# TensorE's work between the steps of a recurrence in other slots, with fewer waits, and one transfer for copies of x

## The edit

Other slots, other waits, one transfer.

The work of TensorE in a block stays the same, but for the matmuls of the convolution for k = 0, which are cut into halves j of the batch (conv_half: twice as many, half as wide). The first slot (s = 0) now holds one half group in place of a whole one, the last slot (s = 15), which was empty, holds drive(0, 3), and other work moves by a slot or so. The four waits ahead of a block's first step are gone; two of them stand behind that step in a new form. The wait for conv_ready[1], before behind the slot of step 10, stands behind that of step 7 and also takes the place of those for y_ready, tail_step and conv_ready[0]. The copies of x for both k come in one transfer, which waits for the matmuls of k = 1 to be done with the copies before it.

```diff
@@ -107,7 +107,7 @@
         x_now_in = sem("x_now_in")
         early_in = [[sem(f"early_in{n}{k}") for k in range(2)] for n in range(EARLY)]
         third_in = [sem(f"third_in{k}") for k in range(2)]
-        slot_in = [sem(f"slot_in{k}") for k in range(2)]
+        slot_in = sem("slot_in")
         stored = [sem(f"stored{r}") for r in range(OUT_RING)]
         cleared = sem("cleared")
         warmed = sem("warmed")
@@ -156,11 +156,12 @@
             def load_third(k):
                 sp.dma_start(third4[:, k, :, :, :].rearrange("p c j n -> p (c j n)"), x4[2, :, k]).then_inc(third_in[k], 16)
 
-            def load_slot(n, k):
+            def load_slots(n):
 
                 if n > 3:
-                    sp.wait_ge(conv_summed[k], n)
-                sp.dma_start(slots4[:, k, :, :, :].rearrange("p c j n -> p (c j n)"), x4[n, :, k]).then_inc(slot_in[k], 16)
+                    sp.wait_ge(conv_summed[1], n)
+                sp.dma_start(slots4[:, :, :, :, :].rearrange("p k c j n -> p (k c j n)"),
+                             x4[n].rearrange("p k n -> p (k n)")).then_inc(slot_in, 16)
 
             def load_x(n):
                 sp.dma_start(x_sb[:, :, :, n * JCOLS:(n + 1) * JCOLS],
@@ -186,8 +187,7 @@
             load_third(0)
             load_third(1)
             load_x(2)
-            load_slot(3, 0)
-            load_slot(3, 1)
+            load_slots(3)
             load_x_now(2)
             load_x(3)
             load_x(4)
@@ -195,12 +195,10 @@
                 if n >= 1:
                     store(2 * n - 1)
                 if n + 4 < BLOCKS:
-                    load_slot(n + 4, 0)
-                    load_slot(n + 4, 1)
+                    load_slots(n + 4)
                 if n + 4 == BLOCKS:
-                    for k in range(2):
-                        sp.wait_ge(conv_summed[k], BLOCKS)
-                        sp.sem_inc(slot_in[k], 16 * 3)
+                    sp.wait_ge(conv_summed[1], BLOCKS)
+                    sp.sem_inc(slot_in, 16 * 3)
                 if n + 5 < BLOCKS:
                     load_x(n + 5)
                 store(2 * n)
@@ -380,6 +378,16 @@
                                             src[:, k, q, :, first:first + JCOLS],
                                             start=g == 0, stop=g == 1, skip_group_check=True)
                 if g == 1:
+                    last.then_inc(conv_summed[k], 1)
+
+            def conv_half(to, src, k, j, g):
+
+                first = CHUNK * (1 - g)
+                for q in range(TILES):
+                    last = nc.tensor.matmul(to[q * Q:(q + 1) * Q, j, :], diag[:, g, k * TILES + q, :],
+                                            src[:, k, q, j, first:first + JCOLS],
+                                            start=g == 0, stop=g == 1, skip_group_check=True)
+                if j == 1 and g == 1:
                     last.then_inc(conv_summed[k], 1)
 
             def project(f, k):
@@ -485,10 +493,6 @@
 
             with pe.Fori(0, BLOCKS) as n:
                 for s in range(STEPS):
-                    if s == 0:
-                        for k in range(2):
-                            pe.wait_ge(slot_in[k], n * 16 + 16)
-                            pe.wait_ge(conv_read[k], n * 16 + 16)
                     pe.wait_ge(h_ready[0], n * 16 + (s + 1))
                     step(s, 0, 0)
                     pe.wait_ge(h_ready[1], n * 16 + (s + 1))
@@ -496,43 +500,43 @@
                     step(s, 1, 0)
                     step(s, 1, 1)
 
-                    if s < 4:
-                        conv_group(conv_ps[s // 2], slots4, s // 2, s % 2)
-                    if s == 4:
-                        pe.wait_ge(prefilled[1], n * 16 + 16)
+                    if s == 0:
+                        pe.wait_ge(slot_in, n * 16 + 16)
+                        pe.wait_ge(conv_read[1], n * 16 + 16)
+                        conv_half(conv_ps[0], slots4, 0, 0, 0)
+                    if s == 1:
+                        conv_half(conv_ps[0], slots4, 0, 0, 1)
+                        conv_half(conv_ps[0], slots4, 0, 1, 0)
+                    if s == 2:
+                        conv_half(conv_ps[0], slots4, 0, 1, 1)
+                    if s in (3, 4):
+                        conv_group(conv_ps[1], slots4, 1, s - 3)
+                    if s == 5:
                         pe.wait_ge(x1_ready, n * 16 + 16)
+                        pe.wait_ge(x_now_in, n * 16 + 16)
                         drive(1, 0)
-                    if s == 5:
+                    if s == 6:
                         drive(1, 1)
                         drive(1, 2)
-                    if s == 6:
+                    if s == 7:
                         drive(1, 3)
-                        pe.wait_ge(x_now_in, n * 16 + 16)
-                        pe.wait_ge(tail_step, n * TAIL + (TAIL + SCANNED_IN))
-                    if s == 7:
+                        pe.wait_ge(conv_ready[1], n * 16 + 48)
+                    if s in (8, 9):
+                        outputs(s - 8)
+                    if s == 10:
                         inputs(x_now[:, :, :, :], 0)
                         inputs(x_now[:, :, :, :], 1)
-                    if s == 8:
-                        pe.wait_ge(y_ready, n * 16 + 32)
-                        outputs(0)
-                    if s == 9:
-                        outputs(1)
-                    if s == 10:
-                        pe.wait_ge(conv_ready[0], n * 16 + 48)
-                        project(0, 0)
-                        pe.wait_ge(conv_ready[1], n * 16 + 48)
-                    if s == 11:
-                        project(0, 1)
-                        project(1, 0)
-                    if s == 12:
-                        project(1, 1)
+                    if s in (11, 12):
+                        project(s - 11, 0)
+                        project(s - 11, 1)
+                    if s == 13:
                         pe.wait_ge(prefilled[0], n * 16 + 32)
                         pe.wait_ge(x1_ready, n * 16 + 24)
-                    if s == 13:
                         drive(0, 0)
+                    if s == 14:
                         drive(0, 1)
-                    if s == 14:
                         drive(0, 2)
+                    if s == 15:
                         drive(0, 3)
 
 
@@ -770,14 +774,11 @@
                             if TAPS_AT[0][i] == s:
                                 tap(n + 3, i)
                     if n + 3 == BLOCKS and s == 8:
-                        for k in range(2):
-                            dve.wait_ge(conv_ready[k], 16 * BLOCKS)
-                            dve.sem_inc(conv_read[k], 16 * 2)
-                            dve.sem_inc(conv_ready[k], 16 * 2)
+                        dve.wait_ge(conv_ready[1], 16 * BLOCKS)
+                        dve.sem_inc(conv_read[1], 16 * 2)
                     if n + 2 == BLOCKS and s == 7:
                         dve.wait_ge(y_ready, 16 * BLOCKS)
-                        dve.sem_inc(tail_step, TAIL)
-                        dve.sem_inc(y_ready, 16)
+                        dve.sem_inc(conv_ready[1], 16 * 2)
                     if n + 1 == BLOCKS and s == 3:
                         dve.wait_ge(x1_ready, 8 * HALVES)
                         dve.sem_inc(x1_ready, 8)
```

## The program it belongs to

```python
def L0(x, conv_w, ...):                 # conv_w = cond[:, None, :], 16 taps
    conv = conv_b + sum(x_pad[:, k:k + L, :] * conv_w[k, 0] for k in range(K))
    proj = conv @ Wp + bp
    B_t, C_t = softplus(proj[..., :N]), tanh(proj[..., N:])
    u = x @ Ws + bs
    def step(state, inputs):
        u_t, b_t, c_t = inputs
        state = decay * state + dt * b_t * u_t
        return (state, c_t * state)
    ...
    return y @ Wo + bo

def L1(x, h0, Wx, Wh, b):               # h0 = cond
    xW = einsum('ntd,dh->nth', x, Wx) + b
    def step(h_prev, xw_t):
        h_next = tanh(h_prev @ Wh + xw_t)
        return (h_next, h_next)
    ...

x = x + L0(x, cond, ...)
x = x + L1(x, cond, ...)
```

## Baseline

| what | value |
|---|---|
| time, median of 3 (lowest to highest) | 226.23 us (225.35 to 226.44) |
| the profiled execution: its time, its span | 226.34 us, 224.6 us |
| mean granted TensorE clock | 0.983 of full |
| TensorE matmuls busy | 201.7 us (90%) |
| VectorE busy | 163.8 us (73%) |
| ScalarE busy | 131.9 us (59%) |
| Wh matmuls (L429) | 124.6 us busy, 8192 |
| tanh activations (L330) | 88.0 us busy, 512 of 184 ns |
| chain that ended last | TensorE 83%, DMA 6%, issue 6% |
| copies of x into slots4 | 26 transfers of 640 KB, 4.6 us to landing |

### One profiled run, no edit

One profiled execution on the slowest core, in us unless ns is written; L12 is line 12 of the kernel. 1 busy time (PEld: TensorE's weight loads), 2 busy tenths in 40 slices (PEclk: granted clock), 3 DMA queues, 4 the chain that ended last, 5 costly groups with the idle time before them and its releaser, 6 DMA issues.

```text
span 224.6 us, 24900 instructions
## 1 busy us (share of the span) xinstructions
PE 201.7 (90%) x11360; PEld 170.6 (76%) x11360; DVE 163.8 (73%) x477; ACT 131.9 (59%) x684; POOL 36.7 (16%) x93
## 2 busy tenths in 40 slices
PE   6789766698999999999999998999999999989994
PEld 6656455588787978787979787878878797878793
DVE  1584884498899898989898989889898989343100
ACT  2351533476767675757576766667676767575442
POOL 2000020111112112121212121211111211211111
PEclk9799988999999999999999999999999999999999
DMA  6999450174655656473728383837463011000000
GB/s 158 356 398 359 128 178 26 53 224 150 186 189 154 187 156 206 123 253 100 273 84 266 100 263 90 266 107 214 162 177 152 23 46 49 23 23 25 23 23 23
DMA packets 20150, 33.65 MB, mean 150 GB/s; under 512 B 1568, under 2 KB 14112, under 8 KB 20128
## 3 DMA queue, kind: packets, MB, share of 16 engines
q1 hardware_dynamic: 19536, 31.99, 45.0%
q10 hardware_dynamic: 592, 1.41, 2.0%
HBM read 29.20 MB, written 4.19 MB: 149 GB/s over the span
## 4 chain that ended last, share of the span: by engine, by line
PE 83%; issue 6%; DMA 6%; SPq 2%; ACT 1%; POOL 0%; POOLq 0%
PE psum L429 38%; PE psum L420 14%; PE psum L379 13%; PE psum L409 7%; PE psum L389 7%; DMA third<-in_x 6%; PE psum L399 4%; ACT h L330 1%; SPq L153 1%; SPq L166 1%; SPq L157 0%; POOL out_sb L234 0%; POOLq L52 0%; POOLq L233 0%
## 5 line engine op out<-in xcount | busy, mean ns | idle before, releaser
L429 PEld LDWEIGHTS psum<-h,Wxh_sb 128*32 128x32 f32 x8192 | 115.2, 110 | 38.3 <-ACT h L330 33.3
L429 PE MATMUL psum<-h,Wxh_sb 128*32 128x16 f32 x8192 | 124.6, 186 | 12.0 <-ACT h L330 8.1
L330 ACT ACTIVATE h<-psum 128x16 f32<-128x16 f32 x512 | 88.0, 184 | 74.3 <-PE psum L429 65.0
L687 DVE SCALAR_TENSOR_TENSOR conv_acc<-x_sb,params,conv_acc 128x256 f32<-128x256 f32 x168 | 74.8, 493 | 0.0
L234 POOL TENSOR_TENSOR out_sb<-x,h 128x128 f32<-128x128 f32 x64 | 32.0, 520 | 96.9 <-ACT h L330 96.9
L420 PE MATMUL psum<-x,Wxh_sb 128*32 128x128 f32 x1056 | 45.7, 275 | 2.0 <-issue 1.8
L379 PE MATMUL psum<-slots,diag 128*32 128x256 f32 x512 | 41.0, 384 | 0.0
L653 DVE SCALAR_TENSOR_TENSOR x<-psum,params,x_sb 128x128 f32<-128x128 f32 x64 | 19.4, 345 | 17.8 <-PE psum L409 14.4
L420 PEld LDWEIGHTS psum<-x,Wxh_sb 128*32 128x32 f32 x1056 | 25.7, 110 | 2.7 <-issue 2.7
L389 PE MATMUL psum<-conv,params 128*32 128x128 f32 x576 | 25.9, 277 | 0.0
L283 ACT ACTIVATE z_sq<-z_exp,shifts 128x128 f32<-128x128 f32 x64 | 24.8, 392 | 0.1
(11 more groups left out here) (52 smaller groups left out, 99.5 us busy)
## 6 DMA issues: line engine op xcount, KB each, us to landing
slots<-in_x SPq DMA_DIRECT2D x26, 640.0 KB, 4.6
x_sb<-in_xb SPq DMA_DIRECT2D x16, 256.0 KB, 6.0
out_dram<-out_sb SPq DMA_DIRECT2D x32, 128.0 KB, 1.7
x_now<-in_xb SPq DMA_DIRECT2D x14, 256.0 KB, 2.5
early<-in_x_first SPq DMA_DIRECT2D x3, 512.0 KB, 9.7
third<-in_x SPq DMA_DIRECT2D x2, 640.0 KB, 12.6
early<-in_x_first ACTq DMA_DIRECT2D x1, 512.0 KB
Wxh_sb<-in_Wxh ACTq DMA_DIRECT2D x1, 512.0 KB, 7.5
```

The costliest lines, as they stand in the source:

```text
L330: nc.scalar.activation(h[:, m, s, :].rearrange("p (j b) -> p j b", j=2), src, ACT.Tanh).then_inc(h_ready[m], 1)
L429: last = nc.tensor.matmul(to[q * Q:(q + 1) * Q], Wh_sb[:, k, at:at + Q], before, start=False, stop=k == 1, skip_group_check=True)
L687: ins = nc.vector.scalar_tensor_tensor(out=(conv if last else conv_acc)[:, k, :, :], in0=x_sb[:, k, :, first:first + JCOLS], scalar=params ...
```

## Measured

New time over old: 1.0187, so slower.

The changed kernel took 230.03 us (median of four, 229.70 to 230.58) against 225.87 us before; the ratio is 1.0187, with a 95% interval of 1.0154 to 1.0220. The profiled execution took 229.70 us with a span of 227.9 us; 3.3 us of the difference can therefore be followed in the two spans, 227.9 and 224.6 us.

What follows compares the result with a forecast made beforehand. The prediction took the chain of Wh matmuls, two tanh, Wh matmuls to set the time in the blocks. It summed 226.2 - 3.2 (edge) + 4.6 (stall at step 8) = 227.6 us, between 223.2 and 231.0.

Steps and rivals of the forecast that it cites:

- The direction, a little slower: Whole kernel: 227.6 us for 226.2; slower by over 0.5% given 0.47, within 0.5% 0.20, faster by over 0.5% 0.33.
- a stall at step 8: Ahead of step 8: TensorE waits for VectorE's last tap, 0.33 us in 14 blocks, 4.6 us lost.
- a gain at the block's edge: Last and first steps of a block: 0.40 us at best, half estimated, 0.20 us a block, 3.2 us in 16 blocks.
- the one transfer: Copies of x: the single transfer has over half a block to land and should cost nothing.
- the steps ahead: Steps of a block ahead of step 8: sum to the same as before, with VectorE paced by them.
- the other fourteen steps: Steps away from the block's edge: nothing counted for other waits removed; those ahead of step 8 sum as before.
- the loop's branch: Block's edge: branch keeps its share behind the filling, gain halved to 0.20 us; if wholly hidden, 0.40 us, 224.4 us.

## Review

### Why the prediction was right in kind and too small

The main cause of the loss is one wait. The change lets TensorE wait for VectorE's last convolution tap ahead of the Wh matmuls of step 8, where before it was waited for three steps later, for the projections. With that wait put back and the rest of the change kept, the kernel took 224.3 us, 0.990 of the kernel before, in place of 230.0; with that wait added alone to the kernel before, 232.9 us, 1.030 of it; and with one of VectorE's taps moved to an earlier idle stretch, TensorE's program untouched, 224.2 us.

- The direction, a little slower, was right, and so was the mechanism: a stall at step 8 that outweighs a gain at the block's edge. The forecast of 1.4 us was a third of the 4.2 us measured. The step that failed is the term for the stall, forecast at 4.6 us and measured at 6.2, and with it a term that was put at nothing, the one transfer, with a first block 1.6 us longer.
- The stall was put at 0.33 us in 14 blocks, 4.6 us. It measured 6.2 us: blocks 1 to 14 took 168.66 us in the changed kernel and 162.48 us with the wait put back, 0.43 us in most blocks (12.03 for 11.60 us). I set the end of VectorE's last tap against the start of step 8 in the kernel before, and took the steps ahead to sum to the same as before. Two things were missing. The Wh matmuls start 0.13 us after the tap's end; and the steps ahead became shorter, so that step 8 is due 5.66 us after the block's start (105.41 to 110.44, and 0.63 for step 7 when nothing holds it) for 5.77 before, while VectorE hardly gets faster (its last tap ended 6.08 us after the block's start, 6.12 before). Together 6.08 + 0.13 - 5.66 = 0.55 us, of which step 8 won back 0.10 and the steps behind it the rest. A slot made faster ahead of a wait for another engine only makes that wait longer.
- Thirteen blocks stalled and not 14, and one of them paid 0.56 us more: in block 2 VectorE had itself stood still for 0.45 us and its last two taps took 1.06 us for 0.86, and the wait handed that on to the chain.
- The edge of the block was put at 0.20 us a block, 3.2 us. Blocks 1 to 14 gained 3.4 us with the wait put back (162.48 for 165.92 us), so the sum came out right, but partly by luck. The two steps at the edge gained 0.33 us a block (1.70 to 1.37 us), and the other fourteen steps, which were taken to stay as they were, lost 0.08 (10.15 to 10.23 us).
- The reason given for the edge was wrong in part. I gave half of the slowness to the loop's branch. With only the four waits moved behind the first step, the last step fell from 0.99 to 0.69 us with the branch still there, so the waits took 0.30 us and the branch little. Behind a filling, as in the changed kernel, the branch does keep a share, some 0.13 us by an estimate (0.75 to 0.77 us for a last step with half a filling, 0.62 or 0.63 for such a step without a branch). Moved by themselves, the four waits took 0.25 us behind the first step, and the kernel gained 0.6%. The change gains because it has two waits there in place of four, and half a filling behind them.
- The one transfer of copies was said to cost nothing. In the later blocks that holds: the kernel before with this edit alone took 0.998 of its time. In the first block it does not. Copies issued late moved 1280 KB at once while the packets of the loop's code were coming in; one packet came late, and TensorE paused 4.0 us (that these packets hold TensorE's code is inferred from their times). The first block took 22.2 us for 20.6; with the wait put back it took 23.1 us with that transfer and 20.95 without it. Of that last difference, 0.9 us are pauses and about 1.0 us, by an estimate, is a stretch in which TensorE's granted clock had fallen to half behind the long pause. The prediction didn't go into the first block at all.
- The sum by the spans: the first step of the first block began 0.96 us earlier (22.4 for 23.4 us; over all fourteen profiles it lay between these), that block took 1.61 us more, blocks 1 to 14 took 2.74 us more (6.18 us of stalls less 3.44), and the last block with the tail 0.04 us less, together 3.35 us. The medians are 4.2 us apart, the two profiled executions 3.4.
- How much of the timed 4.2 us the late copies are stays open: with each half of the copies issued as soon as it could be, and the early wait kept, the kernel took 228.7 us (1.0156, 1.0126 to 1.0185), against 230.0 us (1.0187, 1.0154 to 1.0220), and the intervals overlap. In the profiles that first block was 1.1 us shorter, about 1.0 us of it, by the same estimate, for the stretch at half clock that the changed kernel had and this one had not. Whether that stretch would come without the late copies is not shown.

### What to carry to other kernels

Fewer waits are good only if none is made earlier: a wait merged into a later condition, or moved ahead of work that does not need it, puts the slowest producer on the chain, and its price is the producer's end, plus the hand-over, less the time at which the consumer would have come. Take that time from the changed schedule, not from the old one. Satisfied waits are not free either (0.10 us for an instruction with a wait ahead of a step here), so they belong where the next work has slack; and the first pass of a loop should be looked at by itself, since a transfer there can hold up the code.

### What the runs showed of the hardware

Waits for which nothing comes late cost time on TensorE's queue: with one wait fewer the step was 0.10 us shorter (0.99 to 0.89 us); four took 0.30 us ahead of a step and 0.25 us behind one. The trace has them as instructions of TensorE, 51 ns long with 0.10 us from one start to the next. The loop's branch took part of the last step too: little in an empty slot, about 0.13 us (an estimate) behind half a filling. The hand-over from the end of a VectorE operation to the start of the matmuls that waited for it was 0.13 us in both kernels in which it was on the chain.

The loading of TensorE's code is slow and can be held up. In the kernel before, the queue of code packets moved 8 packets of 16 KB, six of them in the first pass of the loop and none in the passes after it. In that first pass TensorE paused 0.7 to 1.8 us about every 4 us, 6.3 us in all, with nothing shown that it waited for; in the changed kernel it paused once for 4.0 us when a transfer of 1280 KB was under way. That the packets are TensorE's is inferred from their times, 2.3 to 2.8 us ahead of the end of a pause. The Trainium skill, Runtime: NRT & Kernel Launch, section Instruction fetch mechanics, says that code comes in 16 KiB blocks through a DMA queue of the sequencer's own, and that the cost of crossing into the next block is mostly hidden. The size agrees with the trace. That it is hidden does not, if the pauses are the loading's: they take 6.3 us of a first pass of 20.6 us, where a later pass takes 11.84 us.

TensorE's granted clock fell to half in part of the first pass in nine of the fourteen profiles, to 1.2 from 2.4 GHz, and by an estimate each such stretch made the pass about 1.0 us longer (a first pass less its pauses: 12.9 to 13.2 us with none, 13.7 to 14.3 with one). In the four profiles in which TensorE had paused for 3.8 to 4.2 us, one began within 0.8 us of the end of that pause.
